# Attention core of a two-layer program: value runs cut at half the columns, row-maximum turns placed by a reckoning at build time, and the order inside a TensorE step changed

### Which function is being tuned?

```
# both: 16 heads of 8, 4 batches of 1024 tokens
att = softmax(q @ k.T * scale + bias)        # "biased" attention: every key, bias by distance (32 buckets)
att = softmax(where(causal, q @ k.T, -inf))  # "causal" attention: keys up to the query
out = att @ v
```

### What was edited?

Three edits, all in `attend`:

1. `value_parts` cuts each piece's columns at half its width. In the kernel before, a piece with one near and one far stretch had the one in its first part and the other in its second (384 and 128 columns, either way round, in 6 of the 16 biased pieces), and a causal piece of two key tiles had 384 and 128. Now each part has half the columns, and a part can hold two cuts.
2. `plan` no longer places turns by due time alone. It reckons the clocks of PE, ACT and DVE step by step from fixed costs, and puts a turn into a step when its slot is reckoned free, and when it either is due or would not make the next score pair late; what is more than `LATE` = 0.1 of a unit behind its due time goes in at once, except in unit 0. A transpose is an item like the others and waits for its reduction in the reckoning. Further turns are put ahead of the first step, while the DMA that writes the first row of maxima is reckoned to run (4.5 us).
3. A step of PE is written in the order score pair, value run, turns.

```
+    LATE = 0.1
 def value_parts(n):
+        cuts = []          # (var, i, s0, s1, at), as before: by near and far, by key tile
...
+        mid = width(n) // 2
+        parts = ([], [])
+        for var, i, s0, s1, at in cuts:
+            if at < mid < at + s1 - s0:
+                parts[0].append((var, i, s0, s0 + mid - at, at))
+                parts[1].append((var, i, s0 + mid - at, s1, mid))
+            else:
+                parts[at >= mid].append((var, i, s0, s1, at))
+        return parts
 def plan():
+        def top_cost(t):       # PE, DVE
+            return (0.25, 0.38) if t is None else ((t[3] - t[2]) / 2400 + 0.08 + (0.2 if causal and t[2] <= t[1] * P < t[3] else 0),
+                                                   (t[3] - t[2]) / 480 + 0.06)
+        def value_cost(n, part):
+            return 0.07 + sum(0.08 + (s1 - s0) * 0.00165 for var, i, s0, s1, at in value_parts(n)[part])
...
+        lead = max(first_half, 1 - begin1) + AHEAD
...
+        def put(s):
+            u, half, t = ITEMS[x]
+            cost = top_cost(t)
+            pe = max(pe, read[x - 2] + 0.1 if x >= 2 else 0.0) + cost[0]
+            dve = max(dve, pe + 0.2) + cost[1]
+            read.append(dve)
+            if t is None:
+                row_at[u, half] = dve + 4.5
+            if s >= 0:
+                steps[s].append(x)
+            x += 1
+        while x <= turned_at[0, 0] or pe + 0.5 < row_at[0, 0]:
+            put(-1)
+        before_first = x
+        for s in range(NU * NQ_):
+            u, n, pair = s // NQ_, s % NQ_ // NPAIR, s % NPAIR
+            half = half_of[n]
+            while x <= turned_at[u, half]:
+                put(s - 1)
+            e = len(exped)
+            pe = max(pe, row_at[u, half], exped[e + 1 - NBANK] + 0.1 if e + 1 >= NBANK else 0.0)
+            pe += width(n) / 2400 + 0.06 * len(PIECES[n][1])
+            if pair == 0 and n in (LAG, last_of[0] + 1 + LAG):
+                act += 0.59
+            for _ in range(2):
+                act = max(act, pe + 0.2) + 0.117 + width(n) * 0.000835
+                exped.append(act)
+            vn = (n - LAG) % NP_
+            values = value_cost(vn, pair)
+            due = exped[e + 3 - NBANK] + 0.1 if e + 3 >= NBANK else pe
+            pe += values
+            while x < len(ITEMS) and ITEMS[x][0] <= u + 1:
+                cost = top_cost(ITEMS[x][2])
+                ready = read[x - 2] + 0.1
+                if ITEMS[x][2] is None:
+                    ready = max(ready, read[reduced_by[ITEMS[x][:2]]] + 0.35)
+                late = now[s] - due_at[x]
+                if (late < LATE or not s // NQ_) and (ready > pe + 0.05 or late < 0 and pe + cost[0] > due):
+                    break
+                put(s)
+        return steps, before_first
-                for x in range(turned_at[0, 0] + 1):
+                for x in range(BEFORE_FIRST):
                     top_turn(x)
...
                             score_pair(u, n, pair)
+                            if owner >= 0 and value_parts(vn)[pair]:
+                                value_turn(owner, vn, pair)
                             for x in STEPS[u * NQ_ + n * NPAIR + pair]:
                                 top_turn(x)
-                            if owner >= 0 and value_parts(vn)[pair]:
-                                value_turn(owner, vn, pair)
```

More of the change, by code:

```diff
@@ L890, in value_parts @@
         half, segs = PIECES[n]
[L891 to L904, removed]
+        cuts = []
+        for i, q0, q1, at in segs:
+            if causal:
+                cuts.append((0, i, q0, q1, at))
+            else:
+                for var, s0, s1 in ((2, q0, min(q1, (i - 1) * P)), (0, max(q0, (i - 1) * P), min(q1, (i + 2) * P)),
+                                    (1, max(q0, (i + 2) * P), q1)):
+                    if s0 < s1:
+                        cuts.append((var, i, s0, s1, at + s0 - q0))
+        mid = width(n) // 2
[4 more added lines that the diff above has]
+                parts[1].append((var, i, s0 + mid - at, s1, mid))
+            else:
+                parts[at >= mid].append((var, i, s0, s1, at))
+        return parts
     if causal:
@@ L945, in plan @@
     def plan():
[L949 to L968, removed]
-        steps = [[] for _ in range(NU * NQ_)]
-        for x in range(turned_at[0, 0] + 1, len(at)):
-            steps[min(at[x], len(steps) - 1)].append(x)
-        return steps, at
@@ L974, in attend @@
-    STEPS, ITEM_AT = plan()
+        def top_cost(t):
[3 more added lines that the diff above has]
+            return 0.07 + sum(0.08 + (s1 - s0) * 0.00165 for var, i, s0, s1, at in value_parts(n)[part])
+        turns = turns_of(0) + turns_of(1)
+        total = sum(top_cost(t)[1] for t in turns)
@@ new lines, in plan @@
+        first_half = sum(top_cost(t)[1] for t in turns_of(0)) / total
+        cost = [width(n) * 0.00167 + 0.234 for n in range(NP_) for _ in range(NPAIR)]
+        begin1 = sum(cost[:first_of[1] * NPAIR]) / sum(cost)
+        lead = max(first_half, 1 - begin1) + AHEAD
+        due_at, done = [], 0.0
+        for u, half, t in ITEMS:
+            done += top_cost(t)[1] / total if t else 0
+            due_at.append(done - lead)
+        now = [u + sum(cost[:j + 1]) / sum(cost) for u in range(NU) for j in range(NQ_)]
@@ new lines, in plan @@
+        steps = [[] for _ in range(NU * NQ_)]
+        exped, read, row_at = [], [], {}
+        pe = act = dve = 0.0
+        x = 0
+        def put(s):
+            nonlocal pe, dve, x
+            u, half, t = ITEMS[x]
[8 more added lines that the diff above has]
+            x += 1
@@ L976, in attend @@
+        return steps, before_first
+    STEPS, BEFORE_FIRST = plan()
     with ExitStack() as c:
```

### Where does the old version spend its time?

The page is one execution under the profiler, slowest core; times in us unless marked ns, Lnnn a source line. Parts: engine busy times, 40 slices in busy tenths (PEclk is TensorE's granted clock), DMA queues, the critical chain, the costliest instruction groups (busy, mean ns, idle before and its releaser), DMA issues. The chain is left out here.

```text
span 2118.4 us, 39953 instructions
## 1 busy us (share of the span) xinstructions
PE 1674.3 (79%) x14532; PEld 762.4 (36%) x14532; DVE 1538.3 (73%) x2709; ACT 1171.7 (55%) x2150; POOL 844.9 (40%) x1066
## 2 busy tenths in 40 slices
PE   5799999987699999999999626888888886600992
PEld 2666666653122222222222123333333331500771
DVE  4767888778599999999999286788888773560224
ACT  3232222233488888888888624577777675300432
POOL 1100000014378778777777534121111121165454
PEclk8799999998699999999999867899999997555996
DMA  2194000005011101001110126011111101311444
GB/s 78 61 141 81 0 0 0 0 6 149 16 21 36 20 21 36 20 21 31 24 21 5 44 62 164 20 37 37 36 30 30 37 22 47 96 40 55 127 135 140
DMA packets 96017, 102.93 MB, mean 49 GB/s; under 512 B 28288, under 2 KB 62800, under 8 KB 95344
## 3 DMA queue, kind: packets, MB, share of 16 engines
q1 hardware_dynamic: 91760, 92.33, 18.7%
q0 software_dynamic: 4096, 8.43, 1.2%
HBM read 63.65 MB, written 36.80 MB: 47 GB/s over the span
## 5 line engine op out<-in xcount | busy, mean ns | idle before, releaser
L1186 DVE TENSOR_REDUCE ba_at_top<-ps 128x2 f32<-128x1024 f32 x512 | 592.4, 1217 | 51.8 <-PE ps L1101 48.4
L1219 ACT ACTIVATE ba_at_ring<-ps 128x512 f32<-128x512 f32 x1024 | 556.6, 596 | 99.1 <-PE ps L1127 91.3
L1265 POOL TENSOR_TENSOR ba_at_ring<-ba_at_ring,rb_near 128x256 f32<-128x256 f32 (+2 forms) x640 | 480.9, 785 | 181.9 <-ACT ba_at_ring L1219 180.8
L1186 DVE TENSOR_REDUCE ca_at_top<-ps 128x2 f32<-128x1024 f32 (+3 forms) x384 | 354.7, 955 | 94.5 <-PE ps L1111 60.9
L1219 ACT ACTIVATE ca_at_ring<-ps 128x512 f32<-128x512 f32 (+1 forms) x640 | 319.9, 553 | 127.8 <-PE ps L1127 121.8
L1101 PE MATMUL ps<-kop,qop 48*128 48x512 bf16 (+3 forms) x1792 | 332.1, 370 | 64.4 <-DVE ca_at_top L1186 41.0
L1127 PE MATMUL ps<-qop,kop 49*128 49x512 bf16 (+3 forms) x1792 | 325.1, 371 | 30.9 <-DMA qop<-ca_at_negm 7.1
L1146 PE MATMUL ps<-ba_at_ring,ba_at_low 128*32 128x256 f32 (+2 forms) x4096 | 331.9, 397 | 20.6 <-POOL ba_at_ring L1265 14.7
L1255 POOL TENSOR_SCALAR_AFFINE_SELECT ca_at_ring<-ca_at_ring 128x512 f32<-128x512 f32 x128 | 80.0, 637 | 395.5 <-ACT ca_at_ring L1219 395.4
L1127 PEld LDWEIGHTS ps<-qop,kop 49*128 49x128 bf16 x1792 | 83.1, 93 | 381.7 <-ACT ba_at_ring L1219 218.6
L520 ACT ACTIVATE gm_sg<-ps,gm_bias 128x512 f32<-128x512 f32 x128 | 88.0, 687 | 236.0 <-PE ps L460 236.0
(11 more groups left out here) (316 smaller groups left out, 1713.9 us busy)
## 6 DMA issues: line engine op xcount, KB each, us to landing
cs_fc<-in_fc_w SPq DMA_DIRECT2D x32, 256.0 KB, 2.7
qk_parts<-ba_at_ring SPq DMA_DIRECT2D x24, 256.0 KB, 3.7
qop<-qk_parts SPq DMA_DIRECT2D x64, 96.0 KB
kop<-qk_parts SPq DMA_DIRECT2D x64, 96.0 KB
qk_parts<-ca_at_ring SPq DMA_DIRECT2D x24, 256.0 KB, 3.8
ex_xi<-expert_rows_in SPq DMA_DIRECT2D x16, 258.0 KB, 3.0
expert_rows_in<-gm_zero SPq DMA_DIRECT2D x1, 4096.0 KB
expert_rows_out<-gm_zero SPq DMA_DIRECT2D x1, 4096.0 KB
```

Of the source, the lines that this page charges most:

```text
L1186: nc.vector.tensor_reduce(top[:, k0 // CH, half, :, pair, i % HB], k.ps[:, slot:slot + 2, 0:k1 - k0], AX.X, ALU.max).then_inc(a_read, 1)
L1219: nc.scalar.activation(ring[:, ring_of(u, n) * HG + t % HG, 0:width(n)], k.ps[:, B_BANK + bank_of(u, t), 0:width(n)], ACT.Exp).then_inc(ex ...
L1265: ins = nc.gpsimd.tensor_tensor(w, w, a.near[:, u % NG * HG + j, lo - (i - 1) * P:hi - (i - 1) * P], ALU.mult)
```

### How long did it take before?

| | |
|---|---|
| median of three runs | 2119.51 us |
| profiled execution, its own time | 2120.14 us |
| span of the profiled execution | 2118.4 us |
| busy share PE, DVE, ACT, POOL | 79%, 73%, 55%, 40% |
| mean granted TensorE clock | 0.900 of full speed |
| biased attention's exponentials, first to last start | 537.3 to 1203.3 us |
| causal attention's exponentials, first to last start | 1318.8 to 1785.8 us |

### Faster or slower?

New time over old: 0.9713, so faster.

The changed kernel takes 2059.76 us, the median of four runs (2056.6 to 2060.61); beside it the kernel before took 2119.99 (2116.4 to 2123.66). The ratio is 0.9713, 95% interval 0.9693 to 0.9733: 60.2 us went, where 81 were forecast.

The account below looks back on a forecast made before the run. PE and DVE, within 3 us of each other per biased unit, were taken as the limit; causally PE waited for DVE. Gains 18.8 + 42 + 15 + 5 = 81 us off 2119.5 gave about 2039 us, range 2022 to 2060.

Parts of the forecast that it names:

- Biased unit: Biased units after the first: 40.46 to 39.2 us each, gain 1.25, mainly shorter transpose waits; 18.8 us over 15 units.
- Halves: Value runs cut at half the columns: 0.5 us gained per biased unit, 0.2 lost per causal unit.
- Order: Step order: free back to back, but each waiting value run (POOL, copy) waits 0.31 us longer.
- Causal unit: Causal units after the first: 28.19 to 25.4 us each, gain 2.8, mainly less waiting for DVE; 42 us over 15 units.
- The DMAs of a transpose: Issued in the new place of the list, needed a good half unit later: costs nothing.
- Starts: First units: turns fill the initial waits, gaining 15 us (8 to 18) biased and 5 us (0 to 10) causal.
- Outside: Outside the two attentions nothing changes.
- Program order of PE: Matmuls start and end in program order; by that alone the new order loses wherever DVE is the bound.
- The shared port: GpSimd blocks DVE's joins; if all took the long form, biased units cost 0.8 us more, 12 us over 15.
- half of it: Rival, chance 0.24: biased unit stays 40.4 us, causal gains 1.4, starts 20; 41 us faster, 2079.
- Slower: Rival, chance 0.08: waiting first value run of each half starves DVE, biased unit 42.5 us; net 20 us more, 2140.

Follow-up runs that it names:

- experiment 1: Kernel before with only the value runs cut at half the columns, old plan and old step order: 2105.34 us, ratio 0.9919.
- experiment 3: Kernel before with only the step order changed to score pair, value run, turns; old plan and value parts: 2154.96 us, ratio 1.0152.
- experiment 10: Kernel of experiment 7 with AHEAD 0.4 instead of 0.2 of a unit in the biased attention: 2096.56 us, ratio 0.9887.
- experiment 11: Kernel of experiment 9, with biased turns also placed when their slot is reckoned up to 0.3 us late instead of 0.05: 2057.42 us, ratio 0.9703.
- experiment 2: Kernel before with only the new plan, old cuts and old step order: 2065.05 us, ratio 0.9726.
- experiment 4: Kernel before with the new halves and plan but the old step order (score pair, turns, value run): 2053.59 us, ratio 0.9671.
- experiment 5: Changed kernel, the reckoning letting a turn not yet due make the next score pair up to 0.15 us late: 2060.48 us, ratio 0.970.
- experiment 6: Changed kernel with turns ahead of the value run only in the two steps of a unit that wait for the copy: 2062.22 us, ratio 0.9714.
- experiment 8: Changed kernel with the old step order (score pair, turns, value run) in the causal attention only: 2053.86 us, ratio 0.9663.
- experiment 9: Kernel of experiment 8, with causal turns placed when their slot is reckoned up to 0.2 us late instead of 0.05: 2042.22 us, ratio 0.9623.
- experiment 7: Changed kernel with no turns ahead of the first step beyond those of unit 0's first half: 2219.3 us, ratio 1.0458.

### Why was the prediction right, and where its sizes were off?

The direction, the mechanism and the biased attention came out as worked out; the causal attention brought two thirds of its term. Of the forecast terms the biased units after the first brought 16.0 us (18.8 forecast), the causal ones 27.1 (42), the two first units 19.2 (15) and 5.2 (5), and 7.2 us came back outside the attentions (nothing forecast). The measured 2059.76 lies just inside the upper end of the forecast's own range, 2022 to 2060.

- *Biased unit* (forecast 39.2, gain 1.25): 39.08, gain 1.38. The parts differ. The transposes' waits did not fall to 0.6 us but to none; and the wait for POOL did not grow from 0.83 to 1.14 but fell to 0.18. The copy now ends last at both halves, 1.12 a unit where 0.67 was forecast. That the unit came within 0.12 us of the forecast is in part luck, since these errors nearly cancel. The wait for POOL goes with those of the transposes: in the five kernels whose transposes wait 7 to 21 us in 12 units (before, and experiments 1, 3, 10 and 11) PE waits 10 to 14 us for POOL; where they wait at most 6.1 (the changed kernel, and experiments 2, 4, 5, 6, 8 and 9) at most 2.2 (experiment 7, which waits for its rows, is left aside). How the one makes the other was not isolated.
- *Halves* (0.5 us gained in the biased unit, 0.2 lost in the causal): alone they gave 0.66 and 0.10; with the plan in place (experiment 4 against 2) 0.08 and 0.50. The extra cut, put at 0.1 us from bounds of 0 and 0.15, costs from nothing to 0.12 in the steps of the unit shown.
- *Order* (costs 0.31 at each waiting value run): right for the order alone, 0.26 at POOL and 0.22 at the copy. With the plan in place the undisturbed biased unit is 0.22 shorter all the same. Whether that is the order's doing is open, because with the order the length of DVE's joins changed too (below).
- *Causal unit* (forecast 25.4, gain 2.8): 26.31, a gain of 1.88; the fifteen units brought 27.1 of 42 us. This is the term of the sum that was mis-sized. All 3.2 us of waiting for DVE were let go; 2.67 went. The copies took 0.42, near the 0.6 allowed, but the value runs' "issue" waits took 0.20 more. The 0.4 for "turns that stood in bunches now fill steps that had none" went the other way: the old list left two of a unit's 20 steps empty, the reckoning leaves four, with two turns in a step beside each. Experiments 8 and 9 take 4.5 and then 7.4 us of this back over the fifteen units, by changing just these two things, the order and the empty steps.
- *The DMAs of a transpose* (put at nothing, because they are needed "a good half unit later"): wrong. The score pair that needs the row is the fourth behind the transpose, 4.6 us later (750.32 to 754.88; in the kernel before it was the fifth). PE waits for the row only 4 times in 12 units, so the term was small here, but experiment 7 shows what lies one or two steps nearer.
- *Starts* (15 and 5): the biased unit 0 fell from 59.8 to 40.5, which is 19.3; the upper bound was 18. The causal unit 0 fell from 41.7 to 36.5, but unit 1 rose to 30.0.
- *Outside* (nothing changes): 6.6 us came back. Between the attentions all kernels run here show 116 to 120 us, the kernel before 114.9 in its one profile; with the old plan, too (118.4 in experiment 1). So it isn't the plan's doing. Whether the 114.9 is typical of the kernel before stays open.
- *The two rules of the Trainium skill.* Program order of PE ("TensorE: Matmul & The Clock Gate", section on packing small matmuls), by which the new order is a loss where DVE is the bound: experiment 3 confirms the waits, but the loss fell in the causal attention, where DVE is busy 81%, and not in the biased one at 95%. The shared port ("SBUF — State Buffer", section on who interferes with whom), by which longer joins would cost 12 us: the median in the earlier trace rows hides that 15 of the 32 joins of the kernel before, one a unit, take 0.96 to 0.98 us. The trace agrees with that page of the Trainium skill: the join at 831.64 ends at 832.61, just behind the POOL instruction that was running when it began (first row below), and each of the 15 ends 28 to 32 ns behind such an instruction. In the changed kernel the joins begin nearer to the end of a POOL instruction and none takes more than 232 ns (second row); in experiment 4, which differs by the order alone, 29 of the 32 take 0.65 to 0.91 us (third row).

```profile
831.57 1.00 POOL L1265 TENSOR_TENSOR ba_at_ring<-ba_at_ring,rb_near 128x384 f32<-128x384 f32 x1
```

```profile
L1239 DVE TENSOR_TENSOR ba_at_top<-ba_at_top x32: 174/176/232, 527.7 to 1140.6; 128x16 f32<-128x16 f32 x32
```

```profile
L1239 DVE TENSOR_TENSOR ba_at_top<-ba_at_top x32: 175/652/911, 530.1 to 1143.6; 128x16 f32<-128x16 f32 x32
```

So long joins stood in the kernel before and in experiment 4, and left the changed kernel by luck, as the reckoning knows nothing of POOL. Their going explains most of the 0.84 us a unit by which DVE's work fell (38.39 to 37.55), and most of the difference between the two transposes of the earlier trace rows: the one behind the long join waited 1.12 us, the other 0.37. What it is worth in time is not separated from the order. Order and joins together make the 0.22 us between experiment 4 and the changed kernel; and where the order alone was changed (experiment 3), the joins became short as well and the biased unit fell from 40.46 to 40.16.

Of the rivals, "half of it" was nearest in time (2079) and wrong in its place: it put the loss into the biased unit. "Slower" fell: in the biased stretch no turn waits for its slot, and DVE's idle time there went from 2.07 us a unit to 1.52.

### What carries over to other kernels?

A list of work placed by reckoned readiness can take out most waits of an in-order engine, and here it alone was worth nearly all of the gain; but price the order of a step and the accepted wait for each stage by itself: an accepted wait of 0.2 us helped the causal attention, and one of 0.3 hurt the biased one (0.2 there was not run). Work done ahead at the start can be a lead that every later unit lives on: before removing it, count the steps between a producer and its consumer in the steady state. After taking out one wait, look at which of the remaining ones ends last now; here it was ACT's copy and not POOL. And look at the longest and shortest of a group beside its median: half of the joins took five times as long as the other half, and the median showed the short ones.

### What did the runs show that was not expected?

- A stall of PE can cost more than its length. In experiment 3 1.24 us and in experiment 7 2.17 us of waiting were followed by a mean granted clock of 0.65 and 0.59 of full speed; it is then 1.01 us from a value run to the next score pair (816.75 to 817.76) where it is 0.57, and units of 28.66 us took up to 34.3. It need not: the kernel before has the wait of 1.24 us in its causal units too, nine of them at a clock of 1.00. What decides is not shown.
- The lead of a row is spent to the last step: in experiment 7 4.8 us go by from the start of a transpose to the score pair that had to wait for its row (809.85 to 814.64). The changed kernel has four steps between the two, and already waits for the row 4 times in 12 units, 0.2 us at most.
- The profile's page gives a reduction 1218 ns, but in a row of five they follow each other every 1.13 us, so the mean length of one overstates what DVE needs for it by 8%. The group's busy time counts overlaps once (591.3 us for 512, 1.155 each) and is nearer.
